# Transformer layer on eight cores: Q, K and V projected head by head between attention steps

### What does this kernel compute?

```python
def attn(x):                               # 16 heads of 128, T = D = 2048
    q, k, v = heads(x @ Wq), heads(x @ Wk), heads(x @ Wv)
    scores = (q @ k.T) * tril(ones(T, T))  # masked scores are 0, not -inf
    return softmax(scores / T ** 0.5) @ v @ Wo
def ffn(x):                                # ternary(w): w -> {-s, 0, s}, s = mean(|w|) + 1e-8
    return (silu(x @ ternary(Wup).T) * (x @ ternary(Wgate).T)) @ ternary(Wdown).T
x = x + layernorm(attn(layernorm(x)))
x = x + layernorm(ffn(layernorm(x)))
```

### Which lines change?

K, V and Q of the first two heads are projected beside LN1's tiles: V of each tile as it comes (evicted by ScalarE), K and Q of each block of four tiles. Q, V and K of head h+2 then come in 40 pieces of four 512-column matmuls (Q, K) or sixteen 128-column matmuls (V), spread over the first 356 of the 384 attention steps. Groups have one head (`NG=1`), with three buffers for K and V of a head. LN1 has six input tiles in flight instead of five, and four normalised ones instead of eight. All 128 abs tiles lie between attention steps 1 and 351. Two quarters of the first half of Wo are loaded when LN1 ends.

```diff
-    def __init__(self, T=2048, D=2048, E=8192, B=4, NG=2, SUPER=8):
+    def __init__(self, T=2048, D=2048, E=8192, B=4, NG=1, SUPER=8):
...
-    def pieces(i):
-        return range(i * 32 // 45, (i + 1) * 32 // 45) if i < 45 else range(0)
+    NP = 40
+    LE = NE - NH - 4
+    def piece(pc):
+        h, r = divmod(pc, NP)
+        for kind, first in (("k", 24), ("v", 8), ("q", 0)):
+            if r >= first:
+                return h + 2, kind, (r - first) // 4, (r - first) % 4
+    def pieces(e):
+        n = NP * (H - 2)
+        return range(e * n // LE, (e + 1) * n // LE) if e < LE else range(0)
...
-    def abs_g(g, i):
-        return [16 + 16 * g + a for a in range(16) if a * NS // 16 + 1 == i] if g + 1 < NGRP else []
+    def abs_s(e):
+        return [a for a in range(NAB) if a * (LE - 4) // NAB + 1 == e]
...
             g.wait_ge(l1_mv, 1)
-            ld_w(WqL[0], 0)
-            ld_w(WqL[1], 1)
+            for h in (0, 1):
+                g.dma_start(out=wv[h], in_=WvR[h]).then_inc(wv_in[h], 16)
             g.wait_ge(l1_mv, 3)
-            ld_w(WqL[2], 2)
-            ld_w(WqL[3], 3)
+            for h in (0, 1):
+                g.dma_start(out=wk[h], in_=WkL[h]).then_inc(wk_in[h], 16)
+            g.wait_ge(l1_mv, 5)
+            for h in (0, 1):
+                g.dma_start(out=wq[h], in_=WqL[h]).then_inc(wq_in[h], 16)
...
+            g.wait_ge(l1_tr, 2 * TT)
+            ld_wo(0, 0)
+            ld_wo(0, 1)
...
# TensorE
-            for i in range(4):
-                tr1(i)
-            for n, (nb, tb) in enumerate(q_order):
-                proj(n, tb, nb % 4, range(DC))
-                if n < 4:
-                    tr1(4 + n)
-                elif n >= 8 and tb == 1 and nb < 4 + QT:
-                    tr1(QT + nb - 4)
...
+            def proj_v(h, c):
+                n = unit["v", h, c // 4]
+                if c % 4 == 0:
+                    free(n)
...
                 for dc in range(DC):
-                    ins = t.matmul(bank_of(n)[:, 0:gw], h_Tv[:, dc, st * 128:(st + 1) * 128],
-                                   wvg[gi % 2][:, dc * gw:(dc + 1) * gw],
+                    ins = t.matmul(bank_of(n)[:, (c % 4) * 128:(c % 4 + 1) * 128], h_Tv[:, dc, c * 128:(c + 1) * 128],
+                                   wv[h % 2][:, dc * 128:(dc + 1) * 128],
...
+            def tiles_v(i):
+                t.wait_ge(l1_ev[0], i + 1)
+                t.wait_ge(l1_ev[1], i + 1)
+                for h in (0, 1):
+                    proj_v(h, i)
+            for i in range(4):
+                tr1(i)
+                tiles_v(i)
+            for b in (0, 1):
+                for j in range(4):
+                    proj("kkqq"[j], j % 2, b, range(DC))
+                    tr1(4 * b + j + 4)
+                for j in range(4):
+                    tiles_v(4 * b + j + 4)
+            for h in (0, 1):
+                proj("k", h, 2, range(DC))
+                tr1(12 + 2 * h)
+                tr1(13 + 2 * h)
+            for j in range(4):
+                tiles_v(12 + j)
+            for h in (0, 1):
+                proj("k", h, 3, range(DC))
+            for h in (0, 1):
+                suffix(h)
...
-            for gi in range(NGRP):
-                for i in range(NS):
+            for e in range(NE):
+                if e + 2 < NE:
+                    score(e + 2)
+                if turn(e) is not None:
+                    turned(turn(e))
+                for pc in pieces(e):
+                    h, kind, b, qtr = piece(pc)
+                    if suffix_first(pc):
+                        suffix(h)
+                    if kind == "v":
+                        proj_v(h, 4 * b + qtr)
+                    else:
+                        proj(kind, h, b, range(4 * qtr, 4 * qtr + 4))
+                values(e)
```

More of the change, by code:

```diff
@@ L136, in build_program @@
     half_b = 2 * H * TQ
-    xn1 = [at(arena_bc_h, f"xn1_{i}", (128, D), BF16, delta=half_b + 2 * i * D) for i in range(8)]
-    wvg = [at(arena_bc_h, f"wvg{i}", (128, DC * gw), BF16, delta=half_b + 2 * i * DC * gw) for i in (0, 1)]
-    abx = [at(arena_bc_h, f"abx{i}", (128, D), F32, delta=half_b + 4 * DC * gw + 4 * i * D) for i in (0, 1)]
+    xn1 = [at(arena_bc_h, f"xn1_{i}", (128, D), BF16, delta=half_b + 2 * i * D) for i in range(4)]
+    abx = [at(arena_bc_h, f"abx{i}", (128, D), F32, delta=half_b + 8 * D + 4 * i * D) for i in (0, 1)]
     wo1 = at(arena_bc_h, "wo1", (128, DC * hD), BF16, delta=half_b)
@@ L147, in build_program @@
     fsDn = [fsUp[0], fsGt[0], fsUp[1], fsGt[1]]
-    arena_d_h = nc.alloc_sbuf_tensor("arena_d", [128, 2 * NG * T + 2 * TT * vw], BF16)
-    Kb = [at(arena_d_h, f"Kb{i}", (128, NG * T), BF16, delta=2 * i * NG * T) for i in (0, 1)]
-    Vb = [at(arena_d_h, f"Vb{i}", (128, TT * vw), BF16, delta=4 * NG * T + 2 * i * TT * vw) for i in (0, 1)]
+    kw, vb = 2 * T, 2 * TT * vw
+    arena_d_h = nc.alloc_sbuf_tensor("arena_d", [128, (3 * kw + 3 * vb + 4 * D) // 2 + 16], BF16)
+    Kb = [at(arena_d_h, f"Kb{i}", (128, T), BF16, delta=d) for i, d in enumerate((0, kw, 2 * kw + 2 * vb))]
+    Vb = [at(arena_d_h, f"Vb{i}", (128, TT * vw), BF16, delta=d)
+          for i, d in enumerate((2 * kw, 2 * kw + vb, 3 * kw + 2 * vb))]
+    wv = [at(arena_d_h, f"wv{i}", (128, D), BF16, delta=3 * kw + 3 * vb + 2 * i * D) for i in (0, 1)]
     x2 = [at(arena_d_h, f"x2_{i}", (128, D), F32, delta=4 * i * D) for i in range(4)]
@@ L181, in build_program @@
     scr = at(tdn1_h, "scr", (128, 2 * EC), F32)
-    vsufT = [at(tdn1_h, f"vsufT{i}", (QT, vw), BF16, delta=544 * i) for i in (0, 1)]
+    vsufT = [at(tdn1_h, f"vsufT{i}", (QT, vw), BF16, delta=288 * i) for i in range(3)]
     masks_b = at(tdn1_h, "masks_b", (128, 256), BF16, delta=1088)
@@ L244, in build_program @@
     c_v, c_a = S("c_v"), S("c_a")
-    l1_x = [S(f"l1_x{i}") for i in range(5)]
+    l1_x = [S(f"l1_x{i}") for i in range(NX)]
     l1_st, l1_mv, l1_ln, l1_rs = S("l1_st"), S("l1_mv"), S("l1_ln"), S("l1_rs")
@@ L250, in build_program @@
     ab_f = [S(f"ab_f{i}") for i in range(4)]
-    w_in = [S(f"w_in{i}") for i in range(4)]
-    wv_in = [S("wv_in0"), S("wv_in1")]
+    wq_in, wk_in, wv_in = [[S(f"w{n}_in{i}") for i in (0, 1)] for n in "qkv"]
+    va = S("va")
     pj, ev, v1s = S("pj"), S("ev"), S("v1s")
@@ L291, in build_program @@
[L291 to L301, removed]
@@ new lines, in pieces, with suffix_first, turn @@
+    def pieces(e):
+        n = NP * (H - 2)
+        return range(e * n // LE, (e + 1) * n // LE) if e < LE else range(0)
+    def suffix_first(pc):
+        h, kind, b, qtr = piece(pc)
+        return (kind, b, qtr) == ("k", 1, 0)
+    def turn(e):
+        return e // NH - 1 if e % NH == 4 and e >= NH else None
+    unit = {}
+    for b_ in range(4):
+        for kind_ in "vkq" if b_ < 2 else "vk":
+            for h_ in (0, 1):
+                unit[kind_, h_, b_] = len(unit)
+    unit["u", 0], unit["u", 1] = len(unit), len(unit) + 1
@@ new lines, in build_program, with by_act @@
+    U0 = len(unit)
+    for e_ in range(NE):
+        if turn(e_) is not None:
+            unit["t", turn(e_)] = len(unit)
+        for pc_ in pieces(e_):
+            if suffix_first(pc_):
+                unit["u", piece(pc_)[0]] = len(unit)
+            if piece(pc_)[3] == 3:
+                h_, kind_, b_, _ = piece(pc_)
+                unit[kind_, h_, b_] = len(unit)
+    unit["t", H - 1] = len(unit)
+    keys = list(unit)
+    def by_act(key):
+        return key[0] == "v" and key[1] < 2
@@ L321, in build_program, with bank_before @@
+    copied = {}
+    for key in keys:
+        copied[key] = (va, ev)[not by_act(key)], sum(by_act(k) == by_act(key) for k in keys[:unit[key] + 1])
+    def bank_of(n):
+        return bank[n % 4] if n < U0 else bank[6 + n % 2]
+    def bank_before(n):
+        return keys[n - 4] if 4 <= n < U0 else keys[n - 2] if n >= U0 + 2 else None
     NAB = 2 * EC
@@ L465, in _, with ld_wo @@
             g.dma_start(out=U_b[:, :], in_=U_in[:, :]).then_inc(c_in, 16)
[L466 to L485, removed]
+            for h in range(2, H):
+                g.wait_ge(pj, unit["q", h - 2, 1] + 1)
+                g.dma_start(out=wq[h % 2], in_=WqL[h]).then_inc(wq_in[h % 2], 16)
+                g.wait_ge(pj, unit["v", h - 2, 3] + 1)
+                g.dma_start(out=wv[h % 2], in_=WvR[h]).then_inc(wv_in[h % 2], 16)
+                g.wait_ge(pj, unit["k", h - 2, 3] + 1)
+                g.dma_start(out=wk[h % 2], in_=WkL[h]).then_inc(wk_in[h % 2], 16)
+            def ld_wo(half, q):
+                w = DC * hD // 4
+                g.dma_start(out=(wo1, wo2)[half][:, q * w:(q + 1) * w],
+                            in_=WoR[half][:, q * w:(q + 1) * w]).then_inc(wo_in[4 * half + q], 16)
+            g.wait_ge(l1_tr, 2 * TT)
+            ld_wo(0, 0)
+            ld_wo(0, 1)
             for i in range(4):
                 g.wait_ge(ab_f[i], NAB // 4)
[L488 to L492, removed]
+            ld_wo(0, 2)
+            ld_wo(0, 3)
```

(242 more changed lines are left out.)

134 lines of the change are left out of this document (37 added, 97 removed).

### What does the profiler show before the change?

One profiled execution on the slowest core, in us unless ns is written; L12 is line 12 of the kernel. 1 busy time (PEld: TensorE's weight loads), 2 busy tenths in 40 slices (PEclk: granted clock), 3 DMA queues, 4 the chain that ended last, 5 costly groups with the idle time before them and its releaser, 6 DMA issues.

```text
span 2370.0 us, 35199 instructions; the slowest of 8 cores (2355.5 to 2370.0 us)
## 1 busy us (share of the span) xinstructions
PE 2216.2 (94%) x12536; PEld 1156.8 (49%) x12536; DVE 1047.0 (44%) x1555; ACT 1319.4 (56%) x1517; POOL 163.3 (7%) x312
## 2 busy tenths in 40 slices
PE   3999999999999898699999999999999999999974
PEld 2446657766776544344444444444444444444432
DVE  4544455555555426545444444444443213132324
ACT  4322444444444515576677667667666666666473
POOL 1110000000000000000000000000000000000000
PEclk9999999999999999899999999999999999999987
DMA  8789877887886753577767677777664445444663
GB/s 233 158 174 291 226 229 239 249 220 235 240 248 214 143 143 125 186 235 254 238 224 250 238 240 239 242 247 237 226 229 143 143 151 156 151 155 152 188 221 142
DMA packets 109739, 488.97 MB, mean 206 GB/s; under 512 B 12232, under 2 KB 12248, under 8 KB 83968
## 3 DMA queue, kind: packets, MB, share of 16 engines
q1 hardware_dynamic: 65664, 339.77, 44.0%
q0 software_dynamic: 43904, 146.95, 23.5%
HBM read 503.45 MB, written 16.78 MB: 220 GB/s over the span
## 4 chain that ended last, share of the span: by engine, by line
PE 88%; ACT 3%; DVE 3%; issue 3%; DMA 3%; ACTq 0%; DVEq 0%; SPq 0%; POOL 0%; POOLq 0%
PE R L1264 37%; PE R L1271 17%; PE R L1059 13%; PE R L1094 9%; PE R L1193 4%; PE R L1149 3%; PE R L1135 3%; DMA x1t<-xs 1%; DMA fs<-DownR 1%; ACT strip L926 1%; DVE bst L766 1%; DVE stats L545 1%; PE R L1104 0%; PE R L1156 0%; PE R L1114 0%
## 5 line engine op out<-in xcount | busy, mean ns | idle before, releaser
L1264 PE MATMUL R<-h_T,tt 128*128 128x512 bf16 x4032 | 870.7, 379 | 1.9 <-DVE tt L744 1.9
L1264 PEld LDWEIGHTS R<-h_T,tt 128*128 128x128 bf16 x4032 | 394.3, 98 | 477.4 <-issue 2.4
L926 ACT ACTIVATE strip<-R 128x512 bf16<-128x512 f32 (+3 forms) x384 | 178.2, 490 | 320.4 <-DVE R L634 254.2
L1059 PE MATMUL R<-arena_a,wqk 128*128 128x512 bf16 x1280 | 299.0, 382 | 13.8 <-ACT arena_a L900 13.8
L1094 PE MATMUL R<-wvg,arena_a 128*128 128x256 bf16 x2048 | 242.0, 273 | 0.0
L946 ACT ACTIVATE tt<-fs,s_up 128x1024 bf16<-128x1024 f32 x126 | 143.8, 1141 | 139.3 <-PE R L1264 139.3
L1094 PEld LDWEIGHTS R<-wvg,arena_a 128*128 128x128 bf16 x2048 | 199.2, 98 | 27.6
L1059 PEld LDWEIGHTS R<-arena_a,wqk 128*128 128x128 bf16 x1280 | 124.7, 98 | 146.4 <-issue 18.2
L744 DVE TENSOR_TENSOR tt<-tt,G_b 128x1024 bf16<-128x1024 bf16 x126 | 87.2, 692 | 174.9 <-ACT G_b L949 174.9
L1149 PE MATMUL R<-Vb,strip 128*128 128x129 bf16 x1152 | 126.3, 222 | 30.8 <-ACT strip L926 30.3
L744 DVE TENSOR_TENSOR tt<-tt,strip 128x1024 bf16<-128x1024 bf16 x126 | 87.2, 692 | 147.3 <-ACT strip L949 147.3
(11 more groups left out here) (193 smaller groups left out, 2471.7 us busy)
## 6 DMA issues: line engine op xcount, KB each, us to landing
arena_x<-DownR SPq DMA_DIRECT2D x64, 1024.0 KB, 8.1
fs<-UpL SPq DMA_DIRECT2D x126, 512.0 KB, 5.6
fs<-GateL POOLq DMA_DIRECT2D x126, 512.0 KB, 6.7
arena_x<-UpL SPq DMA_DIRECT2D x32, 1024.0 KB, 8.2
arena_x<-GateL SPq DMA_DIRECT2D x32, 1024.0 KB, 7.3
abx<-UpL SPq DMA_DIRECT2D x32, 1024.0 KB, 6.7
abx<-GateL SPq DMA_DIRECT2D x32, 1024.0 KB, 9.1
fs<-DownR SPq DMA_DIRECT2D x64, 512.0 KB, 4.2
```

The lines of the kernel that those rows point to most:

```text
L926: s.activation(pst[e % 4][:, 0:nt * 128], bank[e % 3][:, 0:nt * 128], AF.Exp).then_inc(sx, 1)
L1059: ins = t.matmul(bank_of(n), wsl[:, (dc % 8) * 128:(dc % 8 + 1) * 128], h_Tv[:, dc, tb * 512:(tb + 1) * 512], start=(dc == 0), stop=(dc == ...
L1264: ins = t.matmul(reg[:, th * 512:(th + 1) * 512], w_t[:, dc * 128:(dc + 1) * 128], h2_Tv[:, dc, th * 512:(th + 1) * 512], start=(dc == 0), ...
```

### What were the times without the change?

| what | us |
|---|---|
| time, median of 3 runs | 2368.21 |
| profiled execution, its own time | 2371.53 |
| its span on the slowest core | 2370.0 |
| spans of the eight cores | 2355.5 to 2370.0 |
| TensorE matmul busy | 2216.2 (94%) |
| ScalarE busy | 1319.4 (56%) |
| VectorE busy | 1047.0 (44%) |

### Did it help?

Faster: a run takes 0.8% less time than it did.

| | before | after |
|---|---|---|
| time, us | 2368.21 | 2348.43 (2347.02 to 2350.62, 4 runs) |
| ratio on the same chip, 95% interval | 1 | 0.992 [0.9896, 0.9944] |
| profiled execution, its span on the slowest core | 2371.53, 2370.0 | 2347.04, 2345.5 |
| first matmul of the output projection, mean of eight cores | 831.8 | 811.7 |

The kernel is 0.8% faster, some 19 us. The last line shows where they come from: attention ends 20.1 us earlier, and what follows takes as long as before (the mean span of the eight cores fell by 20.4 us). The profiled cores, 2 before and 5 after, differ by 20.6 us at that point, and their rows are compared here. Some executions of every kernel here are slower, with a lower granted clock on the cores of one die or both; all times and rows in this document are from cores without that.

What follows compares the result with a forecast made beforehand. TensorE was taken to bound the kernel, busy 94 to 97% of attention. Savings of 20 us (start), 10 (attention) and 8 (bare stretch) make 38, less 8 for tile waits: 30 us, so 2338 us, 2315 to 2370 in 8 of 10.

Steps and rivals of the forecast that it cites:

- the start: Before attention: V begins on the first tile, stage takes 115 us, TensorE idle 21 us instead of 41, 20 us saved.
- Amid attention: Attention steps: pieces in nearly every step, of half the size, take about 10 us off P.V's waits for the exponential.
- The stretch without pieces at the end of attention: Last attention steps: bare stretch falls from 48 steps to 28, saving about 8 us.
- V's narrower matmuls: V's projection: 256 columns at 118 ns become two of 128, some 56 ns each; counted as nothing.
- The 8 us taken off for new waits on tiles: Tiles now come without Q's long backlog to hide them; 8 us of the 38 us given back.
- The rival, abs tiles that come late and hold VectorE,: Attention: late abs tiles hold VectorE for 5% of 670 us, time about 2375 us; chance of slower 0.08.

### Why was the prediction right in direction and wrong in size?

Forecast was 2338 us, 30 us faster; 2348.43 us were measured, a ratio of 0.992 [0.9896, 0.9944], some 19 us. **The main cause of the gain is idle time of TensorE amid attention that pieces of projection now cover at the ends of the heads: 22.3 us before, 11.3 after. The start gave 9.5 us more, the last steps without a piece 4.1, and longer busy time, most of it V's, took 4 back.** The part amid attention was tested by runs that only move pieces; the 9.5 and 4.1 us are read from the two traces, and no run takes either part of the change back alone.

- **The step that failed is the start: its idle time was mis-sized.** It read: V begins on the first tile, so the stage of 94 us of work takes 115 us, with 21 us idle instead of 41, and 20 us are saved. The work came out right, with TensorE busy for 94.0 us up to 126 us, just before attention begins. The idle time didn't: 32.0 us, 9.5 saved. The first tile took the 15.2 us that were reckoned with, but after it TensorE waited another 11.0 us for V's weights, which the forecast put at nothing, and 5.3 us for evicted tiles. It looked like weights asked for too late, but with them asked for at once the 11.0 us went, waits for evicted tiles rose from 5.3 to 20.1 us, and the kernel was no faster than with the change as it is (ratio to the kernel before 0.9914 [0.9891, 0.9936]). The forecast counted work of TensorE and forgot to count bytes: two V weights, read as 1 MB each, stand beside the first tiles of 1 MB, on DMA engines that were busy 1.00 from 20 to 40 us, and with the weights first the second tile's statistics began 3.8 us later and the third's 5.3 us. It also overlooked the order of ScalarE, which evicts the first tile only after it has taken up the third tile's statistics (at 20.2 us in the changed kernel, at 25.5 us with the weights first), so that V can't begin when the first tile is transposed. How the 11 us divide between the two, no run shows.
- **Amid attention the sum was right and the reason only half.** Ten microseconds were forecast from pieces "in nearly every step, of half the size", and 11.0 came. But the size isn't the cause: the changed kernel with pieces twice as large was no slower (ratio 0.9894 [0.9871, 0.9916], idle amid attention 7.9 us), and the kernel before with halved pieces gained nothing (1.0002 [0.999, 1.0014]): its waits for the exponential fell by 14 us, but 8 us of waits for copies came in and TensorE's busy time grew by 3.7. What counts is the place. At a head's end the last steps are short, VectorE normalises, and the next P.V is some 1.05 us late. The old order had no piece in steps 0, 24 and 45 to 47 of the 48 steps of a pair of heads, just there. The kernel before with its 32 pieces only moved onto those steps became faster (0.9963 [0.9948, 0.9977], idle amid attention 14.1 us); the changed kernel with its pieces kept out of two steps of each head, its first and its last but one, lost everything (0.9994 [0.9982, 1.0007], 28.3 us idle).
- **The stretch without pieces at the end of attention** was put at 8 us; TensorE's idle time there fell by 4.1 us. The forecast also named 30.8 us as P.V's waits for the exponential; 30.3 us are put down to it, and 9.5 of them lie in this stretch. A run that lengthened the stretch again to 48 steps took 2373.34 us, but it also brought the pieces into step with the heads and left abs sums in the stretch, so the price of a step without pieces stays open.
- **V's narrower matmuls** were counted as nothing. Their distance of 56 ns was right, but the 118 ns of one of 256 columns was its share of busy time; start to start it was 109 ns (1.75 us for 16). Two of 128 columns take 1.78 us for 4096 columns where one of 256 took 1.75, and over the kernel that is most of the 4 us by which TensorE's busy time grew.
- **The 8 us taken off for new waits on tiles** were a fair guess: start and allowance together were forecast at 12 us and came to 9.5.
- **The rival, abs tiles that come late and hold VectorE,** didn't come about: the DMA engines were busy 0.82 amid attention (0.79 before), and none of the waits of TensorE or VectorE there is put down to a transfer. Its price was also added up a little high: 5% of 670 us on 2338 us makes 2372 us, not 2375.

### What carries over to other kernels?

Before filler work is cut finer or made more, find in the timeline where the bottleneck engine really waits, and put filler there: moving equal pieces by a few steps was worth 9 us one way and 21 us the other. Filler in the same phase with a loop can be a bad choice, because each round then meets the same wait, as in the run with exactly 40 pieces in the 24 steps of a head. A wait that only changes its name, from the exponential to a copy, is no gain; so compare the time at which the stretch ends, and not one releaser (with halved pieces even the sum of the waits fell by 4 us, and the time did not). Where a start is held by transfers, add up the bytes that must land before the first block of work, since asking for one of them earlier can only delay another; and look at what each engine of the chain has to do before it comes to that block.

### What was unexpected of the hardware?

- Sixteen transposes of 128 columns took 1.87 us when TensorE began at 15.2 us, and 1.06 us at 53.3 us, though the granted clock of the stretch 0 to 20 us reads 1.00; V's 32 matmuls on the second tile took 3.57 us at 34.8 us, and such a group takes 1.95 us later. That is about half the rate. From 46.3 to 49.5 us, where the granted clock does read 0.50, the lower of the two levels (1.2 GHz), 32 such matmuls took 3.31 us, so the work after the idle start looks like that level too, though the clock's record doesn't show it there. Here V's first tiles pay most of it, where before it was the transposes and the first Q block (6.57 us instead of 3.62).
- In the last attention steps of the kernel before, which have no projection beside them, P.V's four matmuls took 0.64 us instead of 0.39 from 812.5 to 814.5 us, after waits of 1.02 and 1.05 us some 3 us apart; the granted clock from 811.3 to 814.5 us was 0.50, the lower level, and 0.92 from 780 to 833.4 us. With 48 such steps and abs sums among them it was 0.80 from 785 to 837 us.
